# One core of Trainium2: state-space tables made by VectorE alone with unsummed left factors, and attention PSUM buffers and step order rearranged

## The chip, the core and the metric

One Trainium2 chip, one core. The metric is the device time of one execution, in microseconds (us); the times here are medians of several executions. The engines are TensorE (PE in the rows; PEld is its weight load), VectorE (DVE), ScalarE (ACT), GpSimd (POOL) and SyncE (SP, which here only issues DMAs). Each runs its own instruction stream in order and waits for the others on semaphores.

## The reference, cut to what matters

```python
def reference(x, txt, ...):
    h = _L0_tok_ref(log_dt, inv_A_real, A_imag, B_ri, x, 256)   # S4D kernel, 8 batches x 256 positions x 256 channels
    h = concatenate([h, txt], axis=1)                           # + 128 text rows: 8 x 384 x 256
    h = h + _L0_attn_ref(_layernorm(h), ...)
    h = h + _L0_ffn_ref(_layernorm(h), ...)                     # router, 8 experts top 2, shared experts
    return h
# tok:  dA = (1 + A dt/2)/(1 - A dt/2);  K[c,h,l] = 2 Re sum_n (C B)[c,h,n] dA[h,n]^l,   N = 64, L = 256
# attn: sig = sigmoid(x W_ret + b); ret = EMA over the positions (0.5, 0.5)
#       h1 = LN(x + ret)*s + b; out = LN(h1 + gelu(h1 W1 + b1) W2 + b2)*s2 + b2'
```

## The kernel before, in words

The program has three phases that follow one another with a barrier between: `ssm_phase` (the state-space kernel), `attn_phase` and `moe_phase`. The change touches the first two.

**State-space phase.** The power 0 to 255 of dA is split as 64 a + b: right tables `pw` hold powers b = 0..63 of each of 128 channel columns (two halves of 64 states lie on the 128 partitions), left factors `l_re`, `l_im` hold G times the powers 0..3 of dA^64, where G = 2 B C is made by GpSimd (L363 to L370). The powers 1 to 8 are made by VectorE for all columns (L308 to L312). Then the columns are cut in 8 chunks of 16 (`HC`). VectorE makes six chunks in pairs (`DVE_PAIRS`, L317 to L344): even powers from ScalarE's squares (L151, L152), odd ones as products with dA (L130 to L133, L329, L330), then powers of dA^64, four products and two sums for the left factors (L187 to L195). GpSimd makes chunks 2 and 5 in the same time (L372 to L377). TensorE multiplies each chunk as it is ready (L392, L394: 64 float32 matmuls a chunk, each two instructions in the trace), ScalarE copies the sums out (L236) and SyncE stores them to DRAM (L218). Meanwhile SyncE also writes 7.7 MB of zeros for a later phase.

**Attention phase.** A batch (384 rows) goes through a software pipeline of `B + 3` = 11 steps (`iterations`). In step i, `front` works on batch f = i, `mid` on m = i - 1 (the two products W1 and W2), `tail` on t = i - 2, `last` makes router logits; `more` prepares batch i + 1. Each engine's order inside a step is written out by hand. On VectorE: statistics "b" (L693: batch t's block output and batch i+1's input), scan (L699), low halves of the gelus (`splits`, L632), `r_rows` (L730), statistics "a" (L739, with residual update `new_h` and three splits in its gaps), last splits, `x_low` (L743), `residual` (L638), `h1_low` (L663). On ScalarE: gelu 0, tanh (L825), gelu 1, `n2` (L835, it waits for statistics b), gelu 2, xn (L846), gelus 3 and 4, x_hi (L802), gelus 5 to 7, h1n, zn, four h1 copies (L807), zT. On TensorE: `hidden` 0 (six matmuls, L923; `hidden` k+2 waits for gelu k because psF has two slots), the retention product (12 matmuls, L952, into psX), `hidden` 1 to 3, `to_tokens(ret)` into psY, `hidden` 4, xn turned into psX, then `hidden` 5 to 7 between the `down` 0 products (L931), `down` 1 with h1n turned in its middle (L994), zn turned, logits, and the block output turned into psY (L1007).

psX, psY, psF, psG are two PSUM banks each; psX carries the turned inputs and the retention gates, psY both kinds of turned rows.

Of the kernel before, what the change touches and what calls it, by code (L numbers as in the profile page):

```python
# [29 lines left out]
POOL_CHUNKS = (2, 5)  # L30
LEVELS = (8, 16, 32)

DVE_PAIRS = [(0, 1), (3, 4), (6, 7)]
DVE_STEPS = [(k, w) for pair in DVE_PAIRS for w in LEVELS for k in pair]

# [28 lines left out]
def ssm_phase(nc, io, scratch, per, xs):  # L64
# [5 lines left out]
    with ExitStack() as ctx:  # L70
# [5 lines left out]
        b_re = sb("b_re", [P, HP])  # L76
        b_im = sb("b_im", [P, HP])
# [7 lines left out]
        pw_re = sb("pw_re", [P, HP, NB + 1])  # L85
        pw_im = sb("pw_im", [P, HP, NB + 1])
        w_re = sb("w_re", [P, HP, NA])
        w_im = sb("w_im", [P, HP, NA])
        g_re = sb("g_re", [P, HP, B])
        g_im = sb("g_im", [P, HP, B])  # L90
        gn_re = sb("gn_re", [P, HP, B])
        gn_im = sb("gn_im", [P, HP, B])
        l_re = sb("l_re", [P, HP, B, NA])
        l_im = sb("l_im", [P, HP, B, NA])
        tv = [sb(f"tv{j}", [P, HP * 8]) for j in range(4)]
        tp = [sb(f"tp{j}", [P, HC * 32]) for j in range(4)]
        sq_re = sb("sq_re", [P, 2, HC * NB // 4])
        sq_im = sb("sq_im", [P, 2, HC * NB // 4])
# [3 lines left out]
        ident, raw = per["ident"], per["raw"]  # L102

        zero = per["H"][:].rearrange("p t d -> p (t d)")[:, 0:NE * CAP * D // P // ZERO_PARTS]

        raw_loaded, zero_made, zeroed = sem("raw_loaded"), sem("zero_made"), sem("zeroed")
        ident_made = sem("ident_made")
        loads = [sem(f"ssm_load{j}") for j in range(6)]
        exps = sem("exps")
        squared, evens, level = sem("squared"), sem("evens"), sem("level")  # L110
        b_doubled, g_made, g_negated, g_copied = sem("b_doubled"), sem("g_made"), sem("g_negated"), sem("g_copied")
        base = sem("base")
        dve_c = sem("dve_chain")
        pool_c = sem("pool_chain")
        tab = [sem(f"tables{k}") for k in range(NCHUNK)]
        summed = sem("summed")
        evac = sem("evac")
        stored = [sem(f"k_stored{q}") for q in range(2)]
        block = ctx.enter_context(nc.Block())

        def cmul(eng, link, wait, tmp, ore, oim, are, aim, bre, bim):

            products(eng, link, tmp, are, aim, bre, bim)
            wait()
            link(eng.tensor_tensor(ore, tmp[0], tmp[1], ALU.subtract))
            link(eng.tensor_tensor(oim, tmp[2], tmp[3], ALU.add))
            wait()

        def products(eng, link, t, are, aim, bre, bim):
            link(eng.tensor_tensor(t[0], are, bre, ALU.mult))  # L130
            link(eng.tensor_tensor(t[1], aim, bim, ALU.mult))
            link(eng.tensor_tensor(t[2], are, bim, ALU.mult))
            link(eng.tensor_tensor(t[3], aim, bre, ALU.mult))  # L133

        def powers(eng, link, wait, tmp, h, k, n):

            tt = [x[:, 0:n * k].rearrange("p (h k) -> p h k", h=n) for x in tmp]
            cre = pw_re[:, h, k:k + 1].to_broadcast([P, n, k])
            cim = pw_im[:, h, k:k + 1].to_broadcast([P, n, k])
            cmul(eng, link, wait, tt, pw_re[:, h, k + 1:2 * k + 1], pw_im[:, h, k + 1:2 * k + 1],  # L140
                 pw_re[:, h, 1:k + 1], pw_im[:, h, 1:k + 1], cre, cim)

        def chunk(k):
            return slice(k * HC, (k + 1) * HC)

        def powers_of_squares(s, k, w):

            h, half, even = chunk(k), slice(w // 2 + 1, w + 1), slice(w + 2, 2 * w + 1, 2)
            sq = [x[:, s % 2, 0:HC * w // 2].rearrange("p (h k) -> p h k", h=HC) for x in (sq_re, sq_im)]
            nc.vector.wait_ge(squared, 2 * (s + 1))  # L150
            nc.vector.tensor_tensor(pw_re[:, h, even], sq[0], sq[1], ALU.subtract).then_inc(evens, 1)  # L151
            nc.vector.scalar_tensor_tensor(out=pw_im[:, h, even], in0=pw_re[:, h, half], scalar=2.0, in1=pw_im[:, h, half],  # L152
                                           op0=ALU.mult, op1=ALU.mult).then_inc(evens, 1)

        def odd_tmp(w, tmp):

            return [x[:, 0:HC * w // 2].rearrange("p (h k) -> p h k", h=HC) for x in tmp]

        def powers_of_w(eng, link, wait, tmp, h, n):

            s = [x[:, 0:n].rearrange("p (h k) -> p h k", k=1) for x in tmp]
            one, two, three = slice(1, 2), slice(2, 3), slice(3, 4)
            link(eng.tensor_copy(w_re[:, h, one], pw_re[:, h, NB:NB + 1]))
            link(eng.tensor_copy(w_im[:, h, one], pw_im[:, h, NB:NB + 1]))
            wait()
            cmul(eng, link, wait, s, w_re[:, h, two], w_im[:, h, two], w_re[:, h, one], w_im[:, h, one],
                 w_re[:, h, one], w_im[:, h, one])
            cmul(eng, link, wait, s, w_re[:, h, three], w_im[:, h, three], w_re[:, h, two], w_im[:, h, two],
                 w_re[:, h, one], w_im[:, h, one])

        def left_factors(eng, link, wait, tmp, k):

            powers_of_w(eng, link, wait, tmp, chunk(k), HC)
            factor_products(eng, link, tmp, k)
            wait()
            factor_sums(eng, link, tmp, k)
            wait()

        def factor_tmp(tmp):
            return [x[:, 0:HC * B * (NA - 1)].rearrange("p (h c a) -> p h c a", h=HC, c=B) for x in tmp]  # L180

        def factor_products(eng, link, tmp, k):

            h, t4 = chunk(k), factor_tmp(tmp)
            gb = lambda g: g[:, h, :].unsqueeze(3).to_broadcast([P, HC, B, NA - 1])
            wb = lambda w: w[:, h, 1:].unsqueeze(2).to_broadcast([P, HC, B, NA - 1])
            link(eng.tensor_tensor(t4[0], gb(g_re), wb(w_re), ALU.mult))  # L187
            link(eng.tensor_tensor(t4[1], gb(g_im), wb(w_im), ALU.mult))
            link(eng.tensor_tensor(t4[2], gb(gn_re), wb(w_im), ALU.mult))
            link(eng.tensor_tensor(t4[3], gb(gn_im), wb(w_re), ALU.mult))  # L190

        def factor_sums(eng, link, tmp, k):
            h, t4 = chunk(k), factor_tmp(tmp)
            link(eng.tensor_tensor(l_re[:, h, :, 1:], t4[0], t4[1], ALU.subtract))
            link(eng.tensor_tensor(l_im[:, h, :, 1:], t4[2], t4[3], ALU.add))  # L195

        @block.sync
        def _(sp):
            sp.dma_start(dt_bc[0:64, :], io["log_dt"][0:1, 0:HP].to_broadcast([64, HP])).then_inc(loads[0], 16)
            sp.dma_start(dt_bc[64:128, :], io["log_dt"][0:1, HP:2 * HP].to_broadcast([64, HP])).then_inc(loads[0], 16)  # L200
            sp.dma_start(inv_a[:], io["inv_a"]).then_inc(loads[1], 16)
            sp.dma_start(a_im[:], io["a_im"]).then_inc(loads[2], 16)
            sp.dma_start(b_re[:], io["b_ri"][0]).then_inc(loads[3], 16)
            sp.dma_start(b_im[:], io["b_ri"][1]).then_inc(loads[4], 16)
            sp.dma_start(c_in[:], io["c_ri"].rearrange("p r h c -> p (r h c)")).then_inc(loads[5], 16)

            sp.dma_start(raw[:], io["raw_w"]).then_inc(raw_loaded, 16)
            sp.wait_ge(zero_made, 1)
            xs_flat = xs.rearrange("(p r) d -> p (r d)", p=P)
            w = xs_flat.shape[1] // ZERO_PARTS  # L210
            for j in range(ZERO_PARTS):
                sp.dma_start(xs_flat[:, j * w:(j + 1) * w], zero).then_inc(zeroed, 16)
            for k in range(NCHUNK):
                sp.wait_ge(evac, 2 * (k + 1))
                for half in range(2):
                    h0 = half * HP + k * HC
                    dst = scratch[h0:h0 + HC].rearrange("(g j) c (a b) -> (j c a) g b", j=4, b=NB)
                    sp.dma_start(dst, k_out[:, k % 2, half, :].rearrange("p (g b) -> p g b", b=NB)).then_inc(stored[k % 2], 16)  # L218
# [3 lines left out]
            sp.wait_ge(zeroed, 16 * ZERO_PARTS)  # L222

        @block.scalar
        def _(act):
            act.wait_ge(loads[0], 32)
# [11 lines left out]
            for j, x in ((3, b_re), (4, b_im)):  # L238
                act.wait_ge(loads[j], 16)
                nc.scalar.activation(x[:], x[:], ACT.Copy, scale=2.0).then_inc(b_doubled, 1)  # L240
# [1411 lines left out]
```

## Time and profile before

| | us |
|---|---|
| median of 3 runs | 695.76 (695.24 to 695.91) |
| the profiled execution | 696.65 |
| its span, first to last instruction | 694.9 |
| state-space phase | 0 to 126 |
| attention phase | 126 to 403 |
| experts phase | 403 to 695 |

The span is 1.75 us shorter than the execution's time; the profiled execution lies 0.9 us over the median. How to read it: the page's busy shares are averages over three phases with different limits, so each phase is read by its own windows, then the order of events on each engine inside one step.

### The profile page before, as it was taken

The page shows a single profiled execution, that of the slowest core. Times are in us where ns is not written, and L with a number is a line of the kernel's source. Part 1 is how long each engine was busy: PE and PEld are TensorE (multiplying, and loading weights), DVE is VectorE, ACT ScalarE, POOL GpSimd, SP SyncE. Part 2 cuts the span into 40 slices and gives each one's busy share as a digit, 9 for nine tenths or more (in the row PEclk, how much of TensorE's full clock was granted, in tenths as well). Part 3 has the DMA queues.
Part 4 walks back from the last instruction along what each step waited for, and adds up shares of the span by engine and source line. Part 5 has one row for each costly group of instructions (what it writes and reads, how often), then busy time and mean ns, then how long its engine had stood idle before and what let it go on. Part 6 is the DMA issues. An engine that isn't in the chain of part 4 may idle for free. (4 is left out here: it accounts for less than half of the span.)

```text
span 694.9 us, 10344 instructions
## 1 busy us (share of the span) xinstructions
PE 495.8 (71%) x3828; PEld 464.2 (67%) x3828; DVE 484.8 (70%) x1259; ACT 283.2 (41%) x506; POOL 182.0 (26%) x211
## 2 busy tenths in 40 slices
PE   0004053138888989899895357949999999997895
PEld 0004043137878888888785356949999999997895
DVE  7999987286696696786678567516655555557776
ACT  1040221256477677768667143103444444331110
POOL 5769800100000000000000767700000000027773
PEclk9999999977999999999997567979999999999898
DMA  7900202472510120110000232272466665234443
GB/s 268 400 0 2 46 3 55 107 117 75 120 24 1 24 23 1 24 21 3 1 1 0 76 129 92 98 172 58 102 154 150 151 155 138 58 85 131 144 130 114
DMA packets 43013, 60.00 MB, mean 86 GB/s; under 512 B 11864, under 2 KB 37209, under 8 KB 42584
## 3 DMA queue, kind: packets, MB, share of 16 engines
q1 hardware_dynamic: 34728, 43.72, 22.3%
q0 software_dynamic: 7808, 15.67, 9.5%
q8 instruction: 27, 0.44, 0.3%
q14 instruction: 18, 0.15, 0.1%
q10 hardware_dynamic: 432, 0.02, 0.0%
HBM read 32.19 MB, written 27.26 MB: 86 GB/s over the span
## 5 line engine op out<-in xcount | busy, mean ns | idle before, releaser
L392 PE MATMUL psK<-pw_re,l_re 64*32 64x64 f32 x512 | 25.2, 311 | 95.1 <-DVEq L344 95.1
L392 PEld LDWEIGHTS psK<-pw_re,l_re 64*32 64x32 f32 x512 | 22.5, 149 | 95.6 <-DVEq L344 95.6
L1423 ACT ACTIVATE silu_g<-psGU 128x384 f32<-128x384 f32 (+1 forms) x64 | 33.9, 531 | 118.1 <-PE psGU L1493 118.1
L1138 POOL DMA_INDIRECT expert_rows<-ring,slot_in x48 | 52.2, 1088 | 93.2 <-DVEq L708 75.9
L1286 POOL DMA_INDIRECT ring<-expert_out,slot_out x24 | 25.1, 1047 | 173.4 <-DMA expert_out<-y_out 166.4
L1306 DVE TENSOR_TENSOR act_a<-silu_g,psGU 128x384 f32<-128x384 f32 (+1 forms) x64 | 38.5, 601 | 38.0 <-ACT silu_g L1423 37.8
L1491 PE MATMUL psGU<-job_x_hi,sh_w 128*128 128x384 f32 x128 | 47.8, 374 | 20.7 <-DVE act_a L1306 12.8
L612 POOL DMA_DIRECT2D H<-in_ln_bias x8 | 10.4, 1302 | 169.4 <-ACT xn L779 169.4
L797 ACT ACTIVATE g<-psF,b 128x384 f32<-128x384 f32 x64 | 37.6, 588 | 37.9 <-PE psF L916 37.8
L914 PE MATMUL psG<-sh_w,w 128*128 128x384 f32 x128 | 45.1, 352 | 10.8 <-DVE sh_w L632 10.7
L914 PE MATMUL psF<-h_hi,w 128*128 128x384 f32 x128 | 46.5, 364 | 4.8 <-DVE h_lo L663 3.1
L1491 PE MATMUL psGU<-job_x_hi,ex_w 128*128 128x480 f32 x128 | 49.9, 390 | 0.0
L1493 PE MATMUL psGU<-job_x_hi,ex_w 128*128 128x480 f32 x128 | 48.9, 382 | 0.0
L1492 PE MATMUL psGU<-job_x_lo,ex_w 128*128 128x480 f32 x128 | 48.7, 380 | 0.0
L1492 PE MATMUL psGU<-job_x_lo,sh_w 128*128 128x384 f32 x128 | 46.8, 366 | 0.0
L1493 PE MATMUL psGU<-job_x_hi,sh_w 128*128 128x384 f32 x128 | 46.8, 365 | 0.0
L915 PE MATMUL psF<-h_lo,w 128*128 128x384 f32 x128 | 43.6, 341 | 0.0
L916 PE MATMUL psF<-h_hi,w 128*128 128x384 f32 x128 | 43.6, 341 | 0.0
L1325 DVE TENSOR_TENSOR job_x_lo<-psT,job_x_hi 128x960 fp32r<-128x960 f32 x16 | 18.5, 1157 | 35.5 <-ACT job_x_hi L1434 35.5
L916 PE MATMUL psG<-sh_w,w 128*128 128x384 f32 x128 | 43.2, 337 | 0.0
L915 PE MATMUL psG<-sh_w,w 128*128 128x384 f32 x128 | 43.1, 337 | 0.0
L1491 PEld LDWEIGHTS psGU<-job_x_hi,sh_w 128*128 128x128 f32 x128 | 27.3, 213 | 22.0 <-DVE act_a L1306 14.1
(240 smaller groups left out, 1622.7 us busy)
## 6 DMA issues: line engine op xcount, KB each, us to landing
expert_rows<-H SPq DMA_DIRECT2D x10, 768.0 KB, 18.6
xin<-expert_rows SPq DMA_DIRECT2D x8, 960.0 KB, 11.4
expert_out<-y_out SPq DMA_DIRECT2D x16, 480.0 KB, 4.0
raw<-in_ex_w SPq DMA_DIRECT2D x8, 768.0 KB, 7.5
H<-in_ln_bias POOLq DMA_DIRECT2D x8, 384.0 KB, 7.5
out<-H SPq DMA_DIRECT2D x8, 384.0 KB, 2.8
raw<-in_raw_w SPq DMA_DIRECT2D x1, 2304.0 KB, 11.4
ssm_kernel<-k_out SPq DMA_DIRECT2D x16, 128.0 KB, 2.1
```

Source lines behind the costliest of these rows:

```text
L392: pe.matmul(out, l_re[r, h].rearrange("p c a -> p (c a)"), pw_re[r, h, 0:NB], start=True, stop=False)
L797: A.activation(out, psF[:, f % 2, 0:SEQ], ACT.Gelu_apprx_tanh, bias=b1[:, f:f + 1]).then_inc(gelu, 1)
L914: T.matmul(out, w[0][cols_], act_hi, start=first, stop=False)
L915: T.matmul(out, w[0][cols_], act_lo, start=False, stop=False)
L916: return T.matmul(out, w[1][cols_], act_hi, start=False, stop=last)
L1138: G.indirect_dma_start(out=xs[:, :], out_offset=bass.IndirectOffsetOnAxis(ap=slot_in[:, k, b * TB + t:b * TB + t + 1], axis=0), in_=z_stag ...
L1286: G.indirect_dma_start(out=rows_of[b % GATHERS][:, t, k, :], out_offset=None, in_=eo[:, :], in_offset=bass.IndirectOffsetOnAxis(ap=slot_ou ...
L1306: V.tensor_tensor(act_a[par][:, 0:w], silu_g[par][:, 0:w], psGU[:, 2 * par + 1, 0:w], ALU.mult).then_inc(a_ready, 1)
L1423: A.activation(silu_g[par][:, 0:w], psGU[:, 2 * par, 0:w], ACT.Silu).then_inc(silu_ready, 1)
L1491: T.matmul(out, w[0][at], hi, start=first, stop=False)
L1492: T.matmul(out, w[0][at], lo, start=False, stop=False)
L1493: return T.matmul(out, w[1][at], hi, start=False, stop=last)
```

## The change

**State-space phase.** GpSimd makes no tables and no G any more. VectorE works on four groups of 32 columns (`GH`), after powers 1 to 8, three squarings to dA^64 and the products of B with its powers (`be_re`, `be_im`, small tiles of 128 columns). The left factors are no longer summed: VectorE writes the four products C times (B powers) into `l4` and TensorE adds all four by accumulation (128 matmuls a chunk in place of 64), except in the last group, where VectorE sums them. The matmuls of a chunk go round the array's tiles. The loads come in quarters, so there are 14 on SyncE's queue and 8 on ScalarE's; the text rows are loaded in this phase.

**Attention phase.** The block output is turned into psG, not psY, so `down` 0 waits for `n2`. The retention product goes to psY and stands behind `down` 0 of the step before; tanh and scan follow at the end of that step. `splits` begin inside statistics b. The H rows come by one DMA a batch, the first being the queue's first.

```diff
+            def left(g, part):
+                h = group(g)
+                c = [c_in[:, r, h, :].unsqueeze(3).to_broadcast([P, GH, B, NA]) for r in range(2)]
...
+                for r, x, o in ((0, g_re, 0), (1, gn_im, 1)) if part == 0 else ((0, gn_im, 2), (1, gn_re, 3)):
+                    V.tensor_tensor(l4[o][:, g % 2], c[r], x[:, h, :].unsqueeze(2).to_broadcast([P, GH, B, NA]), ALU.mult)
...
+            for g in range(GROUPS):
+                right_level(g, 0, 1)
...
+                left(g, 0)
+                right_level(g, 1, 1)
...
+                left(g, 1)
+                right_level(g, 2, 2)
+                dve.wait_ge(rights, 4 * (g + 1))
...
+                for g in range(HC // 4):
+                    for o in terms:
+                        for j in range(4):
...
+                            for half in range(2):
...
+                sums(k, (0, 2) if k >= NCHUNK - 2 else (0, 1, 2, 3))
...
-W1_BEFORE_RET, W1_BEFORE_R, W2_BEFORE_H1 = 1, 4, 4
-GELU_BEFORE_TANH, GELU_BEFORE_N2, GELU_BEFORE_X, GELU_BEFORE_COPIES = 1, 2, 3, 5
-SPLITS_AFTER_SCAN, SPLITS_IN_LN = 2, 3
+W1_BEFORE_R, W2_BEFORE_H1 = 2, 4
+GELU_BEFORE_N2, GELU_BEFORE_X, GELU_BEFORE_COPIES = 2, 3, 5
+SPLITS_BEFORE_ROWS, SPLITS_IN_LN = 0, 3
...
                 if mid:
-                    for k in range(W1_BEFORE_RET):
-                        hidden(m, k, first)
-                if front:
-                    pe.wait_ge(x_split, f + 1)
...
-                if mid:
-                    for k in range(W1_BEFORE_RET, W1_BEFORE_R):
+                    for k in range(W1_BEFORE_R):
                         hidden(m, k, first)
...
+                    if tail:
+                        pe.wait_ge(n2_ready, t + 1)
                     down(m, 0, range(0, 3))
...
                     down(m, 0, range(5, 8))
+                if more:
+                    retention(f + 1)
+                if mid:
                     down(m, 1, range(0, W2_BEFORE_H1))
...
+                if tail or last:
+                    if front:
+                        pe.wait_ge(h1_copied, (f + 1) * (2 * DC))
```

In steps that have no front (8 and later) ScalarE now does `n2` after two gelus, where it stood behind all eight, and TensorE turns the block output after zn, where it stood ahead.

## Rows read from the trace of the kernel before

**Rows 1.** The page's first line

```profile
span 694.9 us, 10344 instructions
```

**Rows 2.** Windows: length, busy (instructions) by engine, PEclk, DMA share, GB/s

```profile
28.00:62.00 34.00, 0.56 (x22) 0.56 (x26) 33.23 (x74) 8.93 (x18) 27.73 (x41) 1.00 0.17 72
97.00:124.00 27.00, 14.72 (x573) 13.76 (x561) 18.69 (x73) 5.62 (x18) 0.00 (x0) 1.00 0.19 42
116.00:124.00 8.00, 6.64 (x256) 6.38 (x256) 1.05 (x3) 1.54 (x4) 0.00 (x0) 1.00 0.16 37
371.00:372.00 1.00, 0.00 (x0) 0.00 (x0) 0.99 (x5) 0.80 (x2) 0.00 (x0) 1.00 0.00 0
373.00:374.00 1.00, 1.00 (x7) 1.00 (x6) 0.56 (x2) 0.00 (x0) 0.00 (x0) 0.53 0.00 0
```

**Rows 3.** Timeline (start, duration, engine, line), VectorE, tables

```profile
4.81 0.29 DVE L291 SCALAR_TENSOR_TENSOR u<-inv_a,dt_bc 128x128 f32<-128x128 f32 x1 [2.95 <-DMA a_im<-in_a_im]
8.62 0.38 DVE L130 TENSOR_TENSOR tv<-pw_re 128x128 f32<-128x128 f32 x1
...
101.28 0.28 DVE L132 TENSOR_TENSOR tv<-pw_re,pw_im 128x128 f32<-128x128 f32 x1
101.48 0.28 DVE L133 TENSOR_TENSOR tv<-pw_im,pw_re 128x128 f32<-128x128 f32 x1
```

**Rows 4.** Timeline, end of the first phase, ScalarE and SyncE's queue

```profile
122.82 0.39 ACT L236 ACTIVATE k_out<-psK 128x256 f32<-128x256 f32 x1 [1.27 <-PE psK L394]
126.25 0.34 SPq L575 DMA_DIRECT2D ln2s<-in_ln_scale  x1
```

**Rows 5.** Timeline, first batches of attention, VectorE and TensorE

```profile
130.71 1.08 DVE L414 BATCH_NORM_STATS2 st<-H 128x6 f32<-128x256 f32 x3 [13.51 <-DMA H<-in_txt]
140.16 1.07 DVE L414 BATCH_NORM_STATS2 st<-H 128x6 f32<-128x256 f32 x3
145.24 1.81 DVE L699 TENSOR_TENSOR_SCAN ret<-halves,th 128x384 f32<-128x384 f32 x2 [0.83 <-ACT th L825]
...
160.74 0.66 PE L914 MATMUL psF<-h_hi,w 128*128 128x384 f32 x1 [3.14 <-DVE h_lo L663]
```

**Rows 6.** Timeline, TensorE, one full step of attention (step 4)

```profile
241.93 0.43 PE L914 MATMUL psF<-h_hi,w 128*128 128x384 f32 x1
243.07 0.34 PE L914 MATMUL psX<-x_hi,ret_w 128*128 128x384 f32 x1
245.18 0.34 PE L914 MATMUL psF<-h_hi,w 128*128 128x384 f32 x1
...
250.06 0.44 PE L914 MATMUL psF<-h_hi,w 128*128 128x384 f32 x1
252.56 0.41 PE L914 MATMUL psF<-h_hi,w 128*128 128x384 f32 x1 [0.16 <-ACT sh_w L797]
263.89 0.81 PE L903 MATMUL psX<-ident,h1n 128*128 128x128 f32 x6
269.16 0.42 PE L914 MATMUL psF<-h_hi,w 128*128 128x384 f32 x1
```

**Rows 7.** Timeline, VectorE, the same step

```profile
242.21 1.09 DVE L414 BATCH_NORM_STATS2 st<-psY 128x6 f32<-128x256 f32 x3 [1.22 <-PE psY L909]
...
257.61 0.56 DVE L632 TENSOR_TENSOR sh_w<-g,sh_w 128x384 fp32r<-128x384 f32 x1 [0.21 <-ACT sh_w L797]
260.57 0.55 DVE L632 TENSOR_TENSOR sh_w<-g,sh_w 128x384 fp32r<-128x384 f32 x1
261.04 0.95 DVE L659 TENSOR_TENSOR x_lo<-psX,x_hi 128x768 fp32r<-128x768 f32 x1
```

**Rows 8.** Timeline, ScalarE, the same step

```profile
247.58 1.48 ACT L779 ACTIVATE n<-psY,nm,rs 128x256 f32<-128x256 f32 x3
251.35 0.59 ACT L797 ACTIVATE g<-psF,b 128x384 f32<-128x384 f32 x1
```

**Rows 9.** Timeline, TensorE, an idle stretch in step 8

```profile
372.42 0.99 PE L909 MATMUL psY<-ident,r2T 128*128 128x128 f32 x6 [2.83 <-DVE r2T L638]
```

More of the change, by code:

```diff
@@ L29 @@
 NCHUNK = HP // HC
-POOL_CHUNKS = (2, 5)
+GH = 32
+GROUPS = HP // GH
 LEVELS = (8, 16, 32)
-DVE_PAIRS = [(0, 1), (3, 4), (6, 7)]
-DVE_STEPS = [(k, w) for pair in DVE_PAIRS for w in LEVELS for k in pair]
 F_ATT = 1024
@@ L113, in ssm_phase @@
         dve_c = sem("dve_chain")
[L114 to L117, printed above, removed]
+        lefts, rights = sem("lefts"), sem("rights")
+        summed, evac = sem("summed"), sem("evac")
         stored = [sem(f"k_stored{q}") for q in range(2)]
         block = ctx.enter_context(nc.Block())
[L121 to L195, printed above, removed]
+        V, A = nc.vector, nc.scalar
+        def group(g):
+            return slice(g * GH, (g + 1) * GH)
+        def channel(k, j):
+            return (k // (NCHUNK // 2)) * P + j * 64 + (k % (NCHUNK // 2)) * HC
+        def quarters(sp, tile, src, done):
+            for j in range(2):
+                for half in range(2):
+                    sp.dma_start(tile[64 * j:64 * j + 64, ..., 64 * half:64 * half + 64],
+                                 src[64 * half:64 * half + 64, 64 * j:64 * j + 64]).then_inc(done, 16)
@@ L306, in _ @@
             wait()
-            one = lambda x: x[:].unsqueeze(2)
-            link(V.tensor_tensor(pw_re[:, :, 1:2], one(s1), one(s4), ALU.mult))
-            link(V.scalar_tensor_tensor(out=pw_im[:, :, 1:2], in0=one(v), scalar=2.0, in1=one(s4), op0=ALU.mult, op1=ALU.mult))
+            link(V.tensor_tensor(zt_re[:, 0, :], s1[:], s4[:], ALU.mult))
+            link(V.scalar_tensor_tensor(out=zt_im[:, 0, :], in0=v[:], scalar=2.0, in1=s4[:], op0=ALU.mult, op1=ALU.mult))
             wait()
-            for k in (1, 2, 4):
-                powers(V, link, wait, tv, slice(0, HP), k, HP)
@@ new lines, in _ @@
+            square([x[:, 0:HP] for x in tv], zt_re[:, 1, :], zt_im[:, 1, :], zt_re[:, 0, :], zt_im[:, 0, :])
+            for k in (2, 4):
+                t = [x[:, 0:HP * k].rearrange("p (k h) -> p k h", k=k) for x in tv]
+                top = [x[:, k - 1:k, :].to_broadcast([P, k, HP]) for x in (zt_re, zt_im)]
+                wait()
+                multiply(t, zt_re[:, k:2 * k, :], zt_im[:, k:2 * k, :], zt_re[:, 0:k, :], zt_im[:, 0:k, :], *top)
+            wait()
+            dve.sem_inc(eighth, 1)
@@ new lines, in _ @@
+            t = [x[:, 0:HP] for x in tv]
+            square(t, w_re[:, 0, :], w_im[:, 0, :], zt_re[:, 7, :], zt_im[:, 7, :])
+            wait()
+            square(t, w_re[:, 1, :], w_im[:, 1, :], w_re[:, 0, :], w_im[:, 0, :])
+            wait()
+            square(t, w_re[:, 2, :], w_im[:, 2, :], w_re[:, 1, :], w_im[:, 1, :])
+            dve.wait_ge(b_loaded, 128)
+            for a in range(1, NA):
+                wait()
+                multiply(t, be_re[:, a, :], be_im[:, a, :], be_re[:, a - 1, :], be_im[:, a - 1, :], w_re[:, 2, :], w_im[:, 2, :])
@@ new lines, in _ @@
+            wait()
+            dve.wait_ge(c_loaded, 64)
+            for g in range(GROUPS):
+                right_level(g, 0, 1)
+                dve.wait_ge(level, 2 * (2 * g + 1))
+                if g == 0:
+                    dve.wait_ge(g_made, 2)
+                left(g, 0)
+                right_level(g, 1, 1)
+                dve.wait_ge(level, 2 * (2 * g + 2))
+                if g == 0:
+                    dve.wait_ge(g_made, 3)
+                left(g, 1)
+                right_level(g, 2, 2)
+                dve.wait_ge(rights, 4 * (g + 1))
@@ L370, in _, with sums @@
-            pool.sem_inc(g_made, 1)
-            pool.wait_ge(base, 1)
-            for k in POOL_CHUNKS:
-                for w in LEVELS:
-                    powers(nc.gpsimd, link, wait, tp, chunk(k), w, HC)
-                pool.wait_ge(g_negated, 2)
-                left_factors(nc.gpsimd, link, wait, tp, k)
-                pool.sem_inc(tab[k], 1)
         @block.tensor
         def _(pe):
+            def sums(k, terms):
+                for g in range(HC // 4):
+                    for o in terms:
+                        for j in range(4):
+                            h = k * HC + 4 * g + j
+                            slot, col = h // GH % 2, h % GH
+                            for half in range(2):
+                                r = slice(64 * half, 64 * half + 64)
+                                mm = pe.matmul(psK[32 * j:32 * j + 32, half, k % 4, g * NB:(g + 1) * NB],
+                                               l4[o][r, slot, col].rearrange("p c a -> p (c a)"),
+                                               (pw_re, pw_re, pw_im, pw_im)[o][r, h, 0:NB], start=(o == 0), stop=(o == terms[-1]))
+                mm.then_inc(summed, 2)
@@ L765, in _ @@
             x_low(0)
+            scan(0)
             iterations(dve, step)
@@ L934, in down, with retention @@
                     mm.then_inc(w2_mm, 1)
+            def retention(b):
+                pe.wait_ge(x_split, b + 1)
+                if b:
+                    pe.wait_ge(r_ready, b)
+                for n in range(DC):
+                    for k in range(DC):
+                        mm = product(psY[:, n, 0:SEQ], ret_w, (slice(None), k, slice(n * P, (n + 1) * P)),
+                                     x_hi[:, k, :], x_lo[:, k, :], k == 0, k == DC - 1)
+                mm.then_inc(ret_mm, 1)
             def step(i, q):
@@ L1035, in _ @@
             pe.wait_ge(w_low, 1)
+            retention(0)
             iterations(pe, step)
```

412 lines of the change are left out of this document (202 added, 210 removed).

## The prediction

> **What bounds the kernel now.** I read the windows first, then the timeline of each engine, since three phases with a barrier between have three limits and the page's shares mix them. The profiled execution took 696.65 us for a span of 694.9 [rows 1]; the sum is made against that, and 0.9 us is taken off at the end for the median of 695.76. In the state-space phase VectorE is busy almost without a gap (33.23 of 34.00 us in the window from 28), while GpSimd is busy 27.73 of them; the last pair of chunks, made with GpSimd idle, takes VectorE 18.69 us of a 27 us window [rows 2]. So VectorE sets this phase, and it is slowed while GpSimd works. In attention one step lasts 27.23 us (241.93 to 269.16) [rows 6], and no engine is full. What sets it is a ring: block output turned, statistics b (242.21), n2 (247.58), gelu 2, xn, gelu 3 (251.35), `hidden` 5 (252.56), three `down`, `hidden` 6, gelu 6, its split (257.61), the rest of statistics a, split 7 (260.57), and from there TensorE alone: last `down` 0, half of `down` 1, h1n turned (263.89), the other half, zn, logits, block output turned [rows 6 to 8]. From link to link that is 5.6 to n2, 3.8 to gelu 3, 1.2 to `hidden` 5, 5.1 to split 6, 3.0 to split 7, 3.3 to h1n turned, 5.3 to the next step: the whole 27.2, with no slack between the links.
>
> **The tables.** With GpSimd quiet a VectorE operation of 128 columns starts 0.20 us after its predecessor (101.28, 101.48) [rows 3]. I take one column a cycle and a fixed 0.07 us, which fits that, and 0.12 us more where an operation waits for the one ahead: 0.34 for 256, 0.57 for 480, 1.14 for 1024. Loads: ScalarE must issue eight DMAs before its exponentials, each some 0.45 us (this queue's kind of issue shows 0.34 in [rows 4]), so VectorE starts at 6.5, not 4.81, and after the same 3.8 us [rows 3] it is at 10.3. Powers 2 to 8: 0.9 + 2.1 + 3.7 = 6.7. Three squarings and three products with B: 6.8, hence 23.8. ScalarE's strided copies of the low powers lie beside these; uncovered they would cost up to 2 us. A group: level 8 costs 8 x 0.20 + 0.24 = 1.9, level 16 8 x 0.34 + 0.24 = 2.9, level 32 2 x 0.57 + 12 x 0.34 + 0.24 = 5.4, four left products 4.5, together 14.7; four groups 59, the two last sums 2.5: 85.4. TensorE's 128 matmuls of the last two chunks took 6.64 us in [rows 2], 3.3 a chunk. A four-product chunk is then 6.7 and two of them 13.4, which fits under a group's 14.7. The last two chunks have two products each; the first may start 2.1 us before VectorE ends, so TensorE ends at 90.1 and the last copy at 90.8. Before, it ended at 123.2 [rows 4]. **Gain 32.4.** The store and barrier behind it are unchanged. The bounds: a chunk may run faster or slower in the new order. The nearest row gives 52 ns a matmul; at half of that I gain 3 more, at 1.5 times the six large chunks become the bound and the gain falls to some 15.
>
> What lies behind that spacing no row here shows. The Trainium skill (TensorEngine Tiling (Array Packing), Key Properties) says that different tiles can load weights and multiply in parallel; by it the last two chunks would shrink and the time be about 3 us lower. I keep the row's spacing.
>
> **The hand-over.** The first statistics waited until 130.71 for the fourth DMA of SyncE's queue, which starts at 126.25 [rows 4, 5]. After, the needed DMA is the first. Three issues of 0.34 to 0.45 fall away: **gain 1.3** (bounds 0 and 1.5, as one DMA is larger).
>
> **Start of attention.** Batch 1's statistics (140.16, some 4.3 us) lay in the time in which TensorE and ScalarE made the gates of batch 0; the scan came at 145.24 [rows 5]. Now scan(0) stands ahead of them, so they come after it on VectorE and r_rows is 4.4 later. The retention product of batch 1 (12 matmuls at the low clock, 3.8 us) now stands ahead of turning h1n and costs 2.7 beyond the wait for h1n. `hidden` 0 of step 1 came at 160.74 [rows 5], 30.0 after the statistics; I get 37.1. **Loss 7.1.** Step 1 in the same way: loss 2.2.
>
> **A full step.** I follow the ring with the new order.
> - The scan now lies between `residual` and statistics b. Tanh follows the h1 copies, the scan ends about when the rows are turned: nothing lost there.
> - Statistics b carry two splits: 0.7 for the splits (0.35 each, as they fill gaps), 0.5 waiting for gelu 1. n2 comes 1.2 later. Behind n2 on ScalarE stand gelu 2, xn and gelu 3, all 1.2 later, so `hidden` 5 is too; r_rows comes 1.4 earlier, but VectorE then waits for gelu 3, gelu 5 and gelu 6 in its splits, and split 6 and the end of statistics a are still 1.2 late. **+1.2.**
> - The retention product took 2.11 us (243.07 to 245.18) [rows 6] in a time when TensorE had to wait for n2 and gelu 2 anyway. Now it stands behind `down` 0, on the TensorE-only part. It waits for x_low too (0.95 long, right after split 7 [rows 7]), which before had 2 us of cover. **+2.5.**
> - Logits and zn wait for all h1 copies, since they write psX, 0.5 more. **+0.5.**
> - Sum 4.2: 31.4 us in place of 27.23.
> - The vacated place: `hidden` 3 ends at +5.2 of the step and `hidden` 4 must wait for gelu 2 to +9.3, a stretch of 4.1 us without TensorE work. Before it was +7.4 to +8.1 (250.06) [rows 6]. In step 8 TensorE stood idle for 2.83 us [rows 9], and the granted clock, 1.00 in 371 to 372, was 0.53 in 373 to 374 [rows 2], that is, it fell from the 2.4 to the 1.2 GHz level. I expect the same in each step. `hidden` 4, xn turned and `hidden` 5 then run at the low level, partly under the wait for xn: **+1.3**, giving 32.7.
>
> The Trainium skill (TensorE: Matmul & The Clock Gate, What's actually happening) says that the throttled state is the default and activity releases it; by that rule the emptied stretch is a price of this change, and the row agrees.
>
> Steps 3 to 6: 4 x 32.7 + 0.4 = 131.2 against 109.0, **loss 22.2**. Step 2 has no logits but waits for the scan before statistics b: **loss 5.1**. Step 7 has no next batch, but a table load for the router's exponentials delays gelu 0, and now statistics b wait for it through their splits, then n2: **loss 4.0**. In step 8 the router's choice (an estimate of 5 us for 18 small operations that wait for one another) stands ahead of statistics b; before, all eight gelus went ahead of n2, now six of them wait behind it, and the block output is turned after zn: **loss 7.8**. From there to the end the order of the path (statistics, places, scatters, experts) is unchanged: nothing.
>
> **Sum.** -32.4 - 1.3 + 7.1 + 2.2 + 5.1 + 22.2 + 4.0 + 7.8 = +14.7. Profiled 711.4, median **710.5**, slower by 2.1%.
>
> **Rivals.**
> 1. **The clock holds.** For it: one idle stretch is thin evidence for what nine others do. Against: 4.1 us are longer than the 2.83 that lost it [rows 9]. Saves 4 x 1.3 in steps 3 to 6 and about 4 in steps 2, 7 and 8: 701.
> 2. **Faster (the other side).** If VectorE's earlier r_rows (1.4) and the ready gates carry through, that is if a step doesn't wait for gelu 6 behind n2, the step stays at some 28.2. It decides at a step of about 29.7: above, the 33.7 gained before are given back (33.7 less 7.1, 2.2, 4.0 and 7.8 leaves 12.6, or 2.5 in each of steps 2 to 6). Then +1 in five steps, +7.1, +2.2, +2, +3: -14.4, median 681. Against it: the ring's links leave no slack in the old order, so what is put into one lengthens the step.
> 3. **TensorE bounds the tables**, with matmuls at 1.5 times the time: gain falls to 15, median 728. For it: twice the matmuls; against: the row leaves 1.3 us of a group free.
> 4. The tables don't speed up because VectorE was slow for another reason than GpSimd. The window from 97, where only GpSimd's work is missing, speaks against it: folded into the third.
>
> **How the numbers follow.** Forecast 0.62, the clock holds 0.13, faster 0.17, TensorE bound or other slow 0.08. The measurement can tell about 0.2% from no change. Range: the forecast's own terms are good to about 7 us (start 3, ring 1 a step, tables 3), 703 to 718; to hold 8 in 10 it takes in the second case and some of the slow one: 697 to 722. Faster 0.17, same 0.03, slower 0.80.
>
> **What would show it.** Right: last k_out copy near 91 us and VectorE operations of 128 columns 0.2 apart throughout; `hidden` 0 of successive steps 32 to 33 apart; a TensorE gap of some 4 us ahead of `hidden` 4 put down to ScalarE; granted clock at 0.5 behind it; the retention product waiting for x_lo. Wrong: steps below 29, or a last copy after 98 us. What would make me wrong: gelu 2 done before n2's delay matters, or another order of waits in the ring than I followed.

## The result and the profile after

The changed kernel takes 716.78 us (median of 4 runs, 715.0 to 717.85), the kernel before 695.84 in the same session: a ratio of 1.029, 95% interval 1.027 to 1.032. The forecast was 710.5, with 697 to 722 around it. The profiled execution of the changed kernel is its quickest, 715.0; the forecast for a profiled one was 711.4.

First line of the page of the changed kernel, and its busy time by engine:

```profile
span 713.3 us, 11720 instructions
PE 510.4 (72%) x4596; PEld 477.4 (67%) x4596; DVE 454.9 (64%) x1199; ACT 284.2 (40%) x487; POOL 118.3 (17%) x125
```

The span is 18.4 us longer than in [rows 1]. The page alone can't say where, so I cut both executions at the same events.

| stretch | before | after | difference | forecast |
|---|---|---|---|---|
| start to last `k_out` copy | 123.2 | 94.2 | -29.0 | -32.4 |
| to first statistics | 7.5 | 6.3 | -1.2 | -1.3 |
| to `hidden` 0 of step 1 | 30.0 | 36.6 | +6.6 | +7.1 |
| to block output turned, step 1 | 26.2 | 28.6 | +2.4 | +2.2 |
| step 2 | 27.2 | 32.3 | +5.1 | +5.1 |
| steps 3 to 6 | 109.0 | 133.3 | +24.3 | +22.2 |
| step 7 | 26.7 | 31.8 | +5.1 | +4.0 |
| step 8 | 22.7 | 30.6 | +7.9 | +7.8 |
| to the end | 322.5 | 319.7 | -2.8 | 0 |

VectorE in the tables of the changed kernel (timeline: first operation, first of the first group, last); it answers to [rows 3]:

```profile
7.77 0.29 DVE L241 SCALAR_TENSOR_TENSOR u<-inv_a,dt_bc 128x128 f32<-128x128 f32 x1 [7.77 <-ACT inv_a L173]
...
25.57 0.34 DVE L296 TENSOR_TENSOR pw_re<-sq_re,sq_im 128x128 f32<-128x128 f32 x1 [0.33 <-DVE be_im L228]
...
87.01 0.42 DVE L313 TENSOR_TENSOR pw_im<-tv 128x256 f32<-128x256 f32 x1
```

Four groups and their sums take 61.9 us, 14.85 a group; forecast 61.6 and 14.7. The start is 1.3 later than forecast, and ScalarE's eight loads take 5.06 us to issue ahead of its first activation:

```profile
0.81 2.50 ACTq L129 DMA_DIRECT2D inv_a<-in_inv_a  x4
3.34 2.56 ACTq L129 DMA_DIRECT2D be_re<-in_b_ri  x4
5.93 1.28 ACT L171 ACT_TABLE_LOAD   x1 [5.93 <-issue]
```

TensorE in the tables, the instructions with idle time ahead of them (the number in brackets; "issue": it waited for nothing that the profile shows), and one such period in the view of windows; then ScalarE's last copies, and the first statistics. They answer to [rows 2, 4, 5]:

```profile
46.97 0.31 PE L366 MATMUL psK<-pw_re,l 64*32 64x64 f32 x1 [1.42 <-issue]
50.43 0.31 PE L366 MATMUL psK<-pw_re,l 64*32 64x64 f32 x1 [1.42 <-issue]
...
85.52 0.47 PE L366 MATMUL psK<-pw_re,l 64*32 64x64 f32 x16 [2.16 <-issue]
...
88.83 0.32 PE L366 MATMUL psK<-pw_im,l 64*32 64x64 f32 x2 [1.74 <-issue]
...
92.57 0.32 PE L366 MATMUL psK<-pw_im,l 64*32 64x64 f32 x2 [1.69 <-issue]
```

```profile
47.00:50.40 3.40, 2.01 (x128) 1.77 (x128) 3.37 (x5) 1.75 (x4) 0.00 (x0) 1.00 0.04 10
```

```profile
93.46 0.77 ACT L197 ACTIVATE k_out<-psK 128x256 f32<-128x256 f32 x2 [3.09 <-PE psK L366]
...
100.51 1.08 DVE L396 BATCH_NORM_STATS2 st<-H 128x6 f32<-128x256 f32 x3 [13.07 <-DMA H<-ssm_kernel]
```

TensorE works in bursts of 128 recorded matmuls (2.04 us, 16 ns each) with 1.42 us of nothing behind each: 3.46 us for 128, or 27 ns on average, where [rows 2] has 256 in 6.64, 26 ns. The same average, in another form. Behind VectorE's end two such pauses are left.

The granted clock of 1.00 in the windows of the tables is not a level that I can rely on. The same view reads 1.00 in a window where matmuls of 384 columns come 0.32 us apart, against 0.17 apart (287.36, 287.53) in step 5. So in the tables nothing below is drawn from it:

```profile
130.00:132.40 2.40, 2.40 (x10) 2.40 (x9) 0.00 (x0) 0.03 (x1) 0.00 (x0) 1.00 0.00 0
```

```profile
131.10 0.53 PE L904 MATMUL psY<-x_hi,ret_w 128*128 128x384 f32 x1
131.42 0.53 PE L902 MATMUL psY<-x_hi,ret_w 128*128 128x384 f32 x1
```

One step of attention (step 5), TensorE, then ScalarE and VectorE, and windows of it; they answer to [rows 6 to 8] and, for the idle stretch, to [rows 9]:

```profile
264.87 0.42 PE L902 MATMUL psF<-h_hi,w 128*128 128x384 f32 x1
...
269.64 0.33 PE L904 MATMUL psF<-h_hi,w 128*128 128x384 f32 x1
274.19 0.69 PE L902 MATMUL psF<-h_hi,w 128*128 128x384 f32 x1 [4.21 <-ACT sh_w L783]
...
276.27 1.48 PE L891 MATMUL psX<-ident,xn 128*128 128x128 f32 x6
...
287.08 0.44 PE L902 MATMUL psG<-sh_w,w 128*128 128x384 f32 x1 [1.52 <-DVE sh_w L612]
...
287.95 0.44 PE L902 MATMUL psY<-x_hi,ret_w 128*128 128x384 f32 x1
...
290.16 0.34 PE L902 MATMUL psG<-sh_w,w 128*128 128x384 f32 x1
```

```profile
271.71 1.48 ACT L765 ACTIVATE n<-psG,nm,rs 128x256 f32<-128x256 f32 x3 [3.40 <-DVE nm L429]
273.07 0.59 ACT L783 ACTIVATE g<-psF,b 128x384 f32<-128x384 f32 x1
273.54 0.60 ACT L783 ACTIVATE sh_w<-psF,b 128x384 fp32r<-128x384 f32 x1
```

```profile
267.29 0.56 DVE L612 TENSOR_TENSOR sh_w<-g,sh_w 128x384 fp32r<-128x384 f32 x1
...
268.35 0.56 DVE L612 TENSOR_TENSOR sh_w<-g,sh_w 128x384 fp32r<-128x384 f32 x1 [0.26 <-ACT sh_w L783]
...
286.94 0.95 DVE L639 TENSOR_TENSOR x_lo<-psX,x_hi 128x768 fp32r<-128x768 f32 x1
```

```profile
274.20:279.40 5.20, 5.20 (x18) 5.10 (x19) 3.90 (x11) 4.17 (x8) 1.27 (x1) 0.50 0.28 26
```

Read it as a chain: both splits lie inside statistics b (267.29, 268.35), these end at 271.6, n2 follows at 271.71, gelu 2 behind it ends at 274.14, and only then does `hidden` 4 start (274.19). TensorE had ended `hidden` 3 at about 270 and stood idle for 4.21 us, and behind that the granted clock is 0.50, the 1.2 GHz level, in the whole window to 279.4. The retention product comes at 287.95, when x_low (286.94 for 0.95) is done, and `down` 1 goes on at 290.16: 2.2 us, and 0.2 for x_low, on the part of the step in which only TensorE works.

### The profile page after: what moved, and what is told of

The parts are those of the page before. It is cut to its first block and busy times, and to the rows that moved or that the text cites. A ratio compares the mean times of both kernels' runs of the same rounds, so it can differ in the third digit from the quotient of the medians.

```text
span 713.3 us, 11720 instructions
## 1 busy us (share of the span) xinstructions
PE 510.4 (72%) x4596; PEld 477.4 (67%) x4596; DVE 454.9 (64%) x1199; ACT 284.2 (40%) x487; POOL 118.3 (17%) x125
## 5 line engine op out<-in xcount | busy, mean ns | idle before, releaser
L902 PE MATMUL psF<-h_hi,w 128*128 128x384 f32 x128 | 51.8, 405 | 36.4 <-ACT sh_w L783 33.0
L366 PE MATMUL psK<-pw_re,l 64*32 64x64 f32 x896 | 26.3, 310 | 60.5 <-DVE pw_im L313 40.8
L1473 PE MATMUL psGU<-job_x_hi,sh_w 128*128 128x384 f32 x128 | 46.8, 366 | 19.6 <-DVE act_a L1288 10.0
L612 DVE TENSOR_TENSOR sh_w<-g,sh_w 128x384 fp32r<-128x384 f32 x64 | 35.4, 554 | 39.5 <-ACT sh_w L783 38.9
L366 PEld LDWEIGHTS psK<-pw_re,l 64*32 64x32 f32 x896 | 17.9, 141 | 63.6 <-issue 63.6
L902 PEld LDWEIGHTS psF<-h_hi,w 128*128 128x128 f32 x128 | 27.8, 218 | 40.0 <-ACT sh_w L783 36.6
L903 PE MATMUL psF<-h_lo,w 128*128 128x384 f32 x128 | 48.2, 377 | 0.0
L904 PE MATMUL psF<-h_hi,w 128*128 128x384 f32 x128 | 47.9, 374 | 0.0
L1475 PE MATMUL psGU<-job_x_hi,sh_w 128*128 128x384 f32 x128 | 46.0, 359 | 0.0
```

The source lines that it names most:

```text
L366: mm = pe.matmul(psK[32 * j:32 * j + 32, half, k % 4, g * NB:(g + 1) * NB], l4[o][r, slot, col].rearrange("p c a -> p (c a)"), (pw_re, pw_ ...
L612: V.tensor_tensor(g_lo[:, f, :], g[f % NG][:], g_hi[:, f, :].bitcast(F32), ALU.subtract)\
L902: T.matmul(out, w[0][cols_], act_hi, start=first, stop=False)
L903: T.matmul(out, w[0][cols_], act_lo, start=False, stop=False)
L904: return T.matmul(out, w[1][cols_], act_hi, start=False, stop=last)
L1473: T.matmul(out, w[0][at], hi, start=first, stop=False)
```

## The experiments

Each median stands beside the kernel before on the same chip (695.0 to 697.3). Lengths of steps are read from one "block output turned" to the next.

**1 and 2. One part alone.** The new `ssm_phase` with the old `attn_phase` and its loads, and the other way round.

> The new state-space tables with the old attention phase and its old loads. The two traces put the last k_out copy at 94.2 in place of 123.2, so if the two parts add up: 695.8 - 29.0 = 666.8 (664 to 670). If the tables only looked faster because something was moved behind them (the hand-over, the loads of H), 675 or more. TensorE in the tables still comes in bursts of some 2 us with some 1.4 us of nothing between.

> The old tables with the new attention phase and its new loads of H. Additive: 716.8 + 29.0 = 745.8 (742 to 749), with the last k_out copy at about 123 and hidden 0 of step 1 36.6 after the first statistics. If the two parts hide each other's cost somewhere (the clock, the DMA queue), the sum is off by more than 3.

Measured: tables alone 666.87 (ratio 0.958, 0.956 to 0.961), last copy at 94.5, steps 27.2; attention alone 746.92 (1.073, 1.070 to 1.076), last copy at 123.1, 37.0 from statistics to `hidden` 0. The gain of 28.2 and the loss of 51.9 against the common kernel before sum to +23.7; together they gave +20.9 (716.78 - 695.84). So they add up within 3 us, and the change is a good part with a bad one.

**3. Matmuls between, to keep TensorE at work.**

```diff
+                        if k == 4 and 2 <= i < B:
+                            ... wait until psX is free
+                            for _ in range(22):
+                                T.matmul(psX[:, 1, 0:SEQ], w1[0][:, 0, 0:P], h1_hi[:, 0, :], start=True, stop=True)
                         hidden(m, k, first)
```

> The changed kernel, with 22 matmuls of 128x384 more in steps 2 to 7, ahead of hidden 4, into the half of psX that nobody reads there (3.9 us of the 4.2 us in which TensorE was idle); what they compute is overwritten. Clock theory: the granted clock stays at 1.00 behind the gap, hidden 4, xn turned and hidden 5 take 1.4 us less in each of six steps, and the retention product's low spells of steps 3 and 6 go too (1.5 each): 716.8 - 8.4 - 3 = 705.4 (702 to 709). Rival, the waits for xn and gelu 3 and the splits take the gain back: 715 to 717. Second rival, that the extra matmuls bring the clock down later by their own work: 717 or more.

Measured: 707.09 (1.017, 1.014 to 1.021), 9.7 less than with the change. Windows of this kernel, before and behind the start of `hidden` 4 at 270.73:

```profile
268.90:270.70 1.80, 1.51 (x9) 1.19 (x7) 1.76 (x5) 1.80 (x5) 0.00 (x0) 1.00 0.00 0
270.70:274.30 3.60, 3.37 (x19) 2.81 (x20) 2.81 (x6) 3.60 (x8) 1.27 (x1) 1.00 0.00 0
```

`hidden` 4, xn turned and `hidden` 5 run at 1.00. Steps 3 to 6 are 31.9 on average (31.4 to 31.7, and step 6 33.0) in place of 33.3. The low spell in the retention product was expected to go too. It went in step 3; in step 6 the granted clock is 0.50 again in 315 to 318. The clock's part is thus 1.4 a step; the rest of what a step lost is not the clock. Work that nobody needs made the kernel faster.

**4. The retention product back.** Product, tanh and scan at the start of the step, all else as changed.

```diff
-                if more:
-                    retention(f + 1)
...
+                if front and f:
+                    retention(f)
```

> The changed kernel, but the retention product, tanh and scan stand where they were before, at the start of the step (behind hidden 0, gelu 0 and statistics b); psY and psG keep their new roles, and so do the split order and the loads. Position theory (my terms: 2.5 for the product on the TensorE-only part and 1.3 for the clock in each of steps 3 to 6, most of the 7.1 at the start, 2 in each of steps 2 and 7): steps of 28.9 instead of 33.3, 716.8 - 17.6 - 7 - 6 = 686 (681 to 694). Rival, the PSUM roles cost it (down 0 waits for n2, logits and zn for the h1 copies): only the start comes back, 705 to 710.

Measured: 711.53 (1.024, 1.021 to 1.026). The expectation missed by 25 us; the rival's number was nearer, but not its reason. ScalarE and VectorE of this kernel:

```profile
267.05 1.05 ACT L801 ACTIVATE th<-psY,cols 128x384 f32<-128x384 f32 x2 [1.06 <-PE psY L907]
268.10 0.58 ACT L783 ACTIVATE g<-psF,b 128x384 f32<-128x384 f32 x1
```

```profile
269.19 0.56 DVE L612 TENSOR_TENSOR sh_w<-g,sh_w 128x384 fp32r<-128x384 f32 x1 [2.37 <-ACT sh_w L783]
```

The second split, in the middle of statistics b, waits 2.37 us for gelu 1, which is now behind tanh, which is behind the product. VectorE's queue stands still, so n2 and the scan are late, and TensorE is idle for 3.75 us ahead of ret turned, behind which the clock falls as it did in the changed kernel. Steps 3 to 6 are still 32.0 on average.

**5 and 6. No splits inside statistics b**, in the changed kernel, and in that of experiment 4.

```diff
-                             2 if mid else 0, splits)
+                             0, splits)
-SPLITS_BEFORE_ROWS, SPLITS_IN_LN = 0, 3
+SPLITS_BEFORE_ROWS, SPLITS_IN_LN = 2, 3
```

> The changed kernel without the two splits inside statistics b; they stand right behind them, ahead of r_rows. Theory of my term (1.2 a step): n2, gelu 2 and hidden 4 come 1.2 sooner in steps 2 to 8, TensorE's gap shrinks to 3.0 us, nothing else in the ring moves against it: 716.8 - 8 = 708.5 (706 to 711). Rival, VectorE's r_rows and statistics a then end 1.1 later and take it back: 715 to 718.

> The changed kernel with both: retention product, tanh and scan at the start of the step, and no splits inside statistics b. In the run with the retention product back, the second split waited 2.37 us for gelu 1, which stands behind tanh, and n2, the scan and TensorE (3.75 idle ahead of ret turned) waited with it. Interplay theory: without these splits the steps fall to 28 (27.2, 0.5 for the h1 copies, 0.3 for down 0 behind n2), that is 3.9 less than 31.9 in six steps: 711.5 - 23.5 = 688 (684 to 692). Rival, that the new roles of the PSUM buffers cost the rest: 700 or more, steps above 30.

Measured: 701.38 (1.008, 1.005 to 1.011) and 678.79 (0.976, 0.973 to 0.979). The first gains 15.4 where 8 were expected: steps 3 to 6 fall by 1.6 on average (0.7 to 2.2), to 31.75, steps 1, 2 and 8 by 2.0, 1.3 and 1.2, but step 7, in which gelu 0 is late behind the router's exponentials, falls by 5.6, from 31.8 to 26.2. The second kernel has steps of 27.8, as expected, without any stretch over 1.6 us in steps 2 to 7. It is 9 us faster than its forecast of 688, which left out step 1: that fell by 6.7, from 32.4 to 25.7. Step 7 of the second kernel, from one turned block output to the next, then a window behind the stretch in step 5 of the first:

```profile
298.91 0.82 PE L1016 MATMUL psG<-ident,r2T 128*128 128x128 f32 x6
...
326.66 0.82 PE L1016 MATMUL psG<-ident,r2T 128*128 128x128 f32 x6
```

```profile
267.00:269.00 2.00, 2.00 (x8) 1.90 (x8) 2.00 (x3) 2.00 (x6) 0.71 (x1) 0.50 0.00 0
```

In the first kernel TensorE's stretch is 3.00 us (to 266.58) in place of 4.21, and the clock still falls. With 27.8 the new roles of psY and psG cost 0.6 a step, the place of the product with the clock 31.75 - 27.8 = 3.95, the splits 33.3 - 31.75 = 1.6: together the 6.1 that a step lost. These shares hold for this order of removal only. Taken the other way round, by experiment 4 first, the product's place is worth 33.3 - 32.0 = 1.3 and the splits 32.0 - 27.8 = 4.2. The two edits are coupled, and only their sum is a cost of its own.

**7. The order of the matmuls**, in tables alone: per half of the states and per column all products behind one another, as before the change.

> The new tables with the old attention phase, but the matmuls of a chunk in the old order: one half of the states after the other, and all products of one column behind one another, on one tile of the array. In the new order TensorE has bursts of some 2.04 us and 1.42 us of nothing, 128 recorded matmuls in 3.46 us, 27 ns each; in the old order it had 256 in 6.64, 26 ns each, without such stretches. If the average is set by something common to both (the columns, or how fast instructions come), the last k_out copy stays at 94.5 within 0.7 and the time at 666.9. If the order makes tiles work in parallel, the old order needs more than the 14.85 us of a group, and the last copy is 3 or more later.

Measured: 702.3 (1.010, 1.007 to 1.013), last copy at 129.6. Windows in the middle and in the last two chunks:

```profile
55.00:70.00 15.00, 15.00 (x283) 15.00 (x280) 5.08 (x13) 1.31 (x4) 0.00 (x0) 1.00 0.14 32
...
122.00:126.00 4.00, 4.00 (x183) 4.00 (x174) 0.00 (x0) 1.32 (x4) 0.00 (x0) 1.00 0.31 68
```

With four products on one tile, 53 ns for each recorded matmul; with two (last chunks) 22. TensorE is the bound and VectorE waits (5.08 us busy of 15). The order is worth 35 us. The edit changes two things at once: how many products follow one another on a tile, and whether the two halves of the states alternate or stand one behind the other. No run parts them. The clock is no rival: in experiment 3's kernel the view has 0.50 in 55 to 70, with the new order and the same period of 3.46 us.

**8. Half the columns**, in the changed kernel: three of the four products of each column of the table read and write only half of theirs, so most sums are incomplete.

> The changed kernel, but of the four products of a column all except the first read and write 32 columns in place of 64 (so three quarters of the sums lack their second half). In the changed kernel TensorE does 128 recorded matmuls in 2.04 us and then nothing for 1.42. If the pause comes with the number of instructions, the period stays 3.46 us with a shorter burst and a longer pause, and the last k_out copy stays at 94.2 within 0.7. If it comes with the work that the array has done, the period falls to some 2.2 us, and the last copy to 92 or less, as the last two chunks take 4.5 in place of 6.9 behind VectorE.

Measured (one run): 716.0, last copy at 94.0. A period and its pause:

```profile
71.50:75.20 3.70, 1.74 (x128) 1.60 (x128) 3.63 (x6) 0.78 (x2) 0.00 (x0) 0.50 0.17 39
```

```profile
75.71 0.26 PE L367 MATMUL psK<-pw_re,l 64*32 64x32 f32 x1 [2.00 <-issue]
```

The burst is shorter (1.74 us busy, where the changed kernel has 2.03 in the same window), the pause longer (2.00), and the period is 3.74, as one of the changed kernel's (71.48 to 75.22). So the period goes with the number of instructions, not with the columns that the matmuls read. That it is their supply is argued, not shown: the weight loads, one for each recorded matmul, were not altered, and they remain a rival.

**9. B's load behind the exponentials**, with the new loads of H, in tables alone.

> The new tables with the old attention phase, the new loads of H and of the text rows, and B's real part loaded behind ScalarE's exponentials in place of ahead of them (four DMA issues of some 0.63 us fewer ahead of the table load). VectorE starts 2.3 sooner than 7.77, and the first statistics follow the last k_out copy by 6.3 in place of 7.4: 666.9 - 2.3 - 1.1 = 663.5 (662 to 665.5). Rival, the exponentials wait for their loads anyway: 665.8.

Measured: 665.08 (0.956, 0.953 to 0.959). VectorE starts at 6.36, not 5.5, as `a_im`'s load is then the last; the last copy comes at 93.0 and the statistics 6.3 behind it, where it was 7.4. That is 1.8 us less where 3.4 were expected, inside the range but nearer to the rival's 665.8.

**10. Two more places**, both in the kernel of experiment 6: scan(0) behind batch 1's statistics, and six gelus ahead of n2 in step 8.

> The kernel with the retention product back and no splits inside statistics b, and two more edits that the trace keeps apart. First, scan(0) stands behind batch 1's statistics again: my term for these statistics was 4.4, so hidden 0 of step 1 follows the first statistics by 29.6 in place of 34.0. Second, in step 8 six gelus instead of two stand ahead of n2 on ScalarE (more is not possible, since hidden 6 is behind down 0, which waits for n2): TensorE's 5.18 us stretch ahead of hidden 4 goes, and from the block output turned in step 7 to that of step 8 it is 26.5 in place of 31.0 (25 to 28). Together 678.8 - 4.4 - 4.5 = 669.9 (667 to 672.5). Rival for the second: n2 ends at the same time, down 0 waits for it, and the stretch only moves behind hidden 5: 30.

Measured: 672.15 (0.965, 0.962 to 0.969). From the statistics to `hidden` 0 29.7 us in place of 34.0, and step 8 26.9 in place of 31.0. Both as expected; the stretch ahead of `hidden` 4 is gone, and 2.52 us for n2 ahead of `down` 0 are left:

```profile
333.46 0.69 PE L905 MATMUL psG<-sh_w,w 128*128 128x384 f32 x1 [2.52 <-ACT n L764]
```

**11. The tail of the tables**, on top of experiment 9: in the last group level 32 ahead of the second pair of left products, and TensorE adds the first products of both last chunks meanwhile.

```diff
+                if g < GROUPS - 1:
+                    left(g, 1)
                 right_level(g, 2, 2)
+                if g == GROUPS - 1:
+                    left(g, 1)
```

> The new tables and loads with the old attention phase (665.1), and in the last group VectorE makes level 32 of the right tables ahead of the second pair of left products, so that TensorE can add the first product of both last chunks (128 recorded matmuls) while VectorE makes the second, and has only 128 left behind it in place of most of 256. With a period of 3.46 us for 128, the last k_out copy comes 2.4 us sooner, at 90.6: 665.1 - 2.4 = 662.7 (661.5 to 664). Rival, the pauses in TensorE's bursts fall behind VectorE's end whatever the order: 664.5 to 665.5.

Measured: 661.76 (0.951, 0.949 to 0.953; 5 runs), the best version, 55 us under the changed kernel (with the attention phase of before). TensorE's last burst and ScalarE's last copies:

```profile
87.40 2.22 PE L369 MATMUL psK<-pw_im,l 64*32 64x64 f32 x128 [1.52 <-DVE l L327]
```

```profile
89.66 0.77 ACT L197 ACTIVATE k_out<-psK 128x256 f32<-128x256 f32 x2 [0.38 <-PE psK L369]
```

The last 128 come in one burst without a pause; the last copy ends at 90.4, 2.6 sooner. The first statistics are only 1.4 sooner, so only 1.4 of the 3.3 us gained are shown to come from the tail. Step 1 is 1.0 shorter, and the rest lies behind step 8; why is open.

**12. GpSimd busy** beside the new tables alone, with 40 products whose result nobody reads.

> The new tables with the old attention phase (666.9), and on GpSimd 40 products of 128x512 more, one after the other from about 3 us on, on tiles of their own that nobody reads. In the kernel before, the second and third pair of chunks are the same work for VectorE: 38.77 us with GpSimd busy for 34.19, 21.06 with GpSimd idle, or 0.52 us lost for each us in which GpSimd worked. If GpSimd's operations as such slow VectorE, 40 of some 1.25 us cost 26: the last k_out copy at 120 in place of 94.5 (110 to 130) and 692 (682 to 702), with VectorE's operations slow until about 53 and at their old pace behind it. Rival, the new tables are faster for the shape of their work and VectorE was slow for another reason than GpSimd: 94.5 and 667.

Measured: 703.43 (1.010, 1.006 to 1.014; 2 runs), last copy at 131.7, 37 later. Both lie over their ranges (682 to 702, 110 to 130), in the direction of the theory. GpSimd, and VectorE's operations beside it:

```profile
4.52 58.72 POOL L358 TENSOR_TENSOR busy<-busy 128x512 f32<-128x512 f32 x40
```

```profile
47.49 1.16 DVE L221 TENSOR_TENSOR tv<-be_re,w_re 128x128 f32<-128x128 f32 x1
48.57 0.28 DVE L222 TENSOR_TENSOR tv<-be_im,w_im 128x128 f32<-128x128 f32 x1
48.77 1.34 DVE L223 TENSOR_TENSOR tv<-be_re,w_im 128x128 f32<-128x128 f32 x1
50.04 0.28 DVE L224 TENSOR_TENSOR tv<-be_im,w_re 128x128 f32<-128x128 f32 x1
```

An operation of 128 columns takes 0.28 or, every second time, 1.2 to 1.35 us, about the length of one of GpSimd's (58.72 / 40 = 1.47). 37 us lost for 58.7 of GpSimd's work is 0.63 for each, more than the 0.52 that I had taken from the kernel before. There the second and the third pair of chunks are the same work for VectorE, with GpSimd busy and idle:

```profile
49.15:87.92 38.77, 9.65 (x384) 9.17 (x384) 37.49 (x75) 6.01 (x22) 34.19 (x58) 1.00 0.10 22
87.92:108.98 21.06, 10.00 (x384) 9.30 (x384) 19.06 (x74) 4.50 (x16) 0.00 (x0) 1.00 0.17 38
```

The Trainium skill (Trainium Architecture — The Big Picture, What this means for kernel authors) says that the two engines' shared port pair contends by "an exclusive lock (not a bandwidth split)"; the alternation agrees with it.

## Why the prediction was right, and where it was not

**What bounds the kernel.** Right on both: VectorE slowed by GpSimd sets the tables (experiment 12), and the ring sets the step (experiments 3, 5 and 6 take out a link, and the step follows; 4 only puts another wait in its place).

**The tables: 32.4 forecast, 29.0 measured.** The step that failed is the sum to the last copy, in two terms. The loads: 1.3 too early, as a strided load takes 0.63 us to issue on this queue and not 0.45 (some 0.7 more lie in the work behind it). The 0.34 that I set beside it is SyncE's issue (SPq in [rows 4]), not ScalarE's. And the last two chunks: 3.3 each in my sum, 7.9 together from 85.52 to 93.4, with pauses of 1.74 and 1.69 in them.

My reason for the spacing was also wrong, and that its average held is luck. I kept the row's spacing as if it belonged to the matmul. It belongs to the order: four products on one tile behind one another take 53 ns each, a bound that would have made the change another 35 us slower (experiment 7), twice the 17 that my third rival feared. The Trainium skill's rule (TensorEngine Tiling (Array Packing), Key Properties), that tiles can load and multiply in parallel, agrees with bursts of 16 ns against 53; the 3 us that I worked out from it did not come, as the pauses bring the average back to 27.

**Hand-over, start, steps 1, 2 and 8** came within 0.5 each. Experiment 10 confirms the 4.4 us of batch 1's statistics (4.3), and 4 confirms the 2.7 for the product ahead of h1n turned (36.6 to 34.2, 2.4).

**The step.** 32.7 forecast, 33.3 measured on average (34.0, 32.3, 33.3, 33.7). Its terms: the splits 1.2, measured 1.6; product and x_low 2.5 with the clock 1.3, together 3.8, measured 3.95 (read from the rows of step 5, product and x_low are 2.4); the h1 copies 0.5, measured 0.6 for all the new roles together; the clock alone 1.3, measured 1.4. The splits' 1.6 and the 3.95 are shares in the order in which experiments 5 and 6 took them out. Most of what was missing is in the clock. Its low spell behind the gap is not the same in each step: it lasts until some 3.7 us behind the start of `hidden` 4 in step 4, but 5.5 in step 5, and step 5 is 1.0 longer. And in steps 3 and 6 the clock falls a second time, in the retention product, behind an idle stretch of only 1.5 us, and takes 1.5 us more (windows of step 3; steps 2, 4, 5 and 7 have the same stretch and no fall):

```profile
220.00:222.00 2.00, 1.92 (x9) 1.61 (x10) 1.52 (x4) 2.00 (x6) 0.00 (x0) 0.92 0.00 0
222.00:225.00 3.00, 3.00 (x11) 3.00 (x10) 0.00 (x0) 0.52 (x2) 0.00 (x0) 0.50 0.00 0
```

Experiment 3's kernel has such a fall in its step 6, and experiment 5's in its step 5. Why in these steps stays open.

**Step 7**: 4.0 forecast, 5.1 measured. I named the cause (gelu 0 late, the splits in statistics b wait for it); without these splits the step is at 26.2, under the 26.7 of before.

**The end**: 0 forecast, -2.8 measured. In the 36.6 us behind the first scatter the granted clock is 0.64 after and 0.59 before; whether that is all of it I did not trace.

**The sum.** 14.7 forecast, 18.4 measured: 3.4 from the tables, 2.1 from steps 3 to 6, 1.1 from step 7, less 2.8 at the end, the rest small. The end's -2.8, which I had not forecast, hides most of the tables' miss, which is luck.

**Rivals.** "The clock holds" fell: every stretch of 3.0 us and more ahead of `hidden` 4 was followed by 0.50, as in the idle stretch of [rows 9]. The Trainium skill's statement (TensorE: Matmul & The Clock Gate, What's actually happening), that the throttled state is the default and activity releases it, agrees, with experiment 3 as the other half of the evidence. "Faster" fell with steps over its 29.7.

## What to carry to other kernels

A ring without slack prices every insertion: ask for each helper that is moved into a queue what it waits for. Two splits of 0.35 us inside statistics cost 1.6 us a step, and 4.2 to 5.6 where their gelu is late, and they alone undid the repair of experiment 4. Two changes can look like one story and have opposite signs; run each alone before either is tuned. And an experiment that undoes one of two coupled edits can point the wrong way, as 4 did: only 5 and 6 showed that the two edits are coupled.

## What the runs showed of the hardware that I had not expected

- Recorded matmuls of 64x64 on a 64x32 tile: 53 ns with four products on one tile behind one another, 22 to 26 with two, 16 within a burst (27 on average) when each next product goes to another tile.
- Such bursts stop after 128 recorded matmuls with their weight loads; the period is 3.46 to 3.74 us whether they have 64 or 32 columns.
- A VectorE operation of 128 columns takes 0.28 us or about 1.3 beside a busy GpSimd.
- 22 matmuls that nobody needs, in each of six steps, saved 9.7 us.
- The granted clock fell twice in the changed kernel, and once each in the kernels of experiments 3 and 5, behind an idle stretch of 1.5 us that elsewhere did nothing.
- The view's granted clock reads 1.00 in 130 to 132.4, where matmuls come at the pace of the 1.2 GHz level: early in a trace, hold it against the spacing of the matmuls.
